# Attention stage: scores in three pairs of banks, value sums in one bank, projection through the guests' bank

**Trace summary.** The page is one execution under the profiler, slowest core; times in us unless marked ns, Lnnn a source line. Parts: engine busy times, 40 slices in busy tenths (PEclk is TensorE's granted clock), DMA queues, the critical chain, the costliest instruction groups (busy, mean ns, idle before and its releaser), DMA issues. The chain is left out here.

```text
span 1280.3 us, 16229 instructions
## 1 busy us (share of the span) xinstructions
PE 1075.5 (84%) x5850; PEld 383.4 (30%) x5850; DVE 809.3 (63%) x1180; ACT 946.0 (74%) x888; POOL 341.3 (27%) x230
## 2 busy tenths in 40 slices
PE   4656877778779996656998999989998998899996
PEld 3222333333234443222222222222222222234443
DVE  5688999898756664753465466547564443266554
ACT  4676756575368885216988998888988999987884
POOL 3015768676511211321142003300231000001110
PEclk9777999898879998776999999989998999999999
DMA  3001001110011110001110111111110111101112
GB/s 105 10 1 49 34 33 49 35 48 33 1 34 34 34 34 0 1 1 34 24 28 9 24 23 22 26 26 26 25 26 9 42 26 26 44 7 34 34 34 66
DMA packets 24208, 36.73 MB, mean 29 GB/s; under 512 B 7362, under 2 KB 11970, under 8 KB 24130
## 3 DMA queue, kind: packets, MB, share of 16 engines
q1 hardware_dynamic: 24130, 35.71, 10.3%
HBM read 16.82 MB, written 6.29 MB: 18 GB/s over the span
## 5 line engine op out<-in xcount | busy, mean ns | idle before, releaser
L2089 ACT ACTIVATE att_prob<-score_s_ps 128x1536 f32<-128x1536 f32 (+1 forms) x410 | 477.6, 1241 | 56.9 <-PE score_s_ps L1890 54.3
L1905 PE MATMUL score_o_ps<-att_prob,att_va 128*32 128x512 f32 x2048 | 279.3, 618 | 0.0
L1890 PE MATMUL score_s_ps<-att_q_st,att_k_st 32*128 32x512 f16 x1024 | 156.7, 393 | 41.8 <-ACT att_prob L2089 30.9
L741 POOL TENSOR_TENSOR scan_hc<-scan_state,scan_c_rep 128x1024 f32<-128x1024 f32 x64 | 152.4, 2397 | 69.9 <-DVE scan_state L698 69.7
L698 DVE TENSOR_TENSOR_SCAN scan_state<-scan_decay,scan_drive_ps 128x1024 f32<-128x1024 f32 x64 | 143.2, 2271 | 0.8 <-POOL scan_hc L741 0.8
L348 PE MATMUL scan_y_ps<-scan_hc,all_ident 128*128 128x512 f32 x256 | 131.1, 639 | 8.6 <-DVE scan_y_sb L717 6.5
L676 ACT ACTIVATE scan_c_rep<-scan_c_ps 128x1024 f32<-128x1024 f32 x64 | 65.4, 1022 | 84.4 <-PE scan_c_ps L348 84.3
L1890 PEld LDWEIGHTS score_s_ps<-att_q_st,att_k_st 32*128 32x128 f16 x1024 | 37.2, 91 | 254.1 <-ACT att_prob L2089 187.5
L1852 POOL TENSOR_TENSOR guest_qm<-guest_mem,guest_q_sb 128x512 f32<-128x512 f32 x48 | 61.2, 1278 | 189.7 <-DVE guest_mem L2201 170.9
L691 DVE TENSOR_TENSOR scan_drive_ps<-scan_drive_ps,ssm_du_t 128x1024 f32<-128x1024 f32 x64 | 77.5, 1220 | 14.7 <-PE scan_drive_ps L348 14.6
L348 PE MATMUL scan_drive_ps<-ssm_bc,ssm_sel 96*128 96x512 bf16 x128 | 40.8, 402 | 48.8 <-DVE scan_state L698 39.0
(11 more groups left out here) (313 smaller groups left out, 1710.1 us busy)
## 6 DMA issues: line engine op xcount, KB each, us to landing
ffn_w_sel<-w_split SPq DMA_DIRECT2D x16, 512.0 KB, 3.3
w_split<-scan_w_parts SPq DMA_DIRECT2D x8, 512.0 KB, 2.9
att_q_st<-hv_part SPq DMA_DIRECT2D x64, 64.0 KB, 2.1
att_k_st<-hv_part SPq DMA_DIRECT2D x64, 64.0 KB, 2.1
ln_x_half<-in_x SPq DMA_DIRECT2D x8, 256.0 KB, 2.7
scan_w_raw<-in_w1e SPq DMA_DIRECT2D x8, 256.0 KB, 3.3
scan_w_raw<-in_w2e SPq DMA_DIRECT2D x8, 256.0 KB, 3.5
out<-store_out SPq DMA_DIRECT2D x8, 256.0 KB, 2.6
```

What stands on the lines that cost most here:

```text
L741: pool.tensor_tensor(hc[:, n % 4, :], state[:, n % 2, :], c_rep[:, n % 4, :], ALU.mult).then_inc(weighed.sem, 1)
L1890: last = pe.matmul(s_ps[e % 2][:, k, :], k_st[rows, g % 2, kc * P:(kc + 1) * P], q_st[rows, g % 2, HALVES[half]], start=True, stop=True)
L1905: last = pe.matmul(o_ps[half][32 * j:32 * j + 32, :], va[:, g % 2, kc, j, :], prob[:, (GH * v + j) % RING, :], start=kc == 0, stop=kc == K ...
L2089: act.activation(prob[:, first % RING:first % RING + k, :], s_ps[e % 2][:, 0:k, :], ACT.Exp).then_inc(exped.sem, 1)
```

**Starting point.**

| | before |
|---|---|
| median of three runs | 1280.29 us (1277.09 to 1282.15) |
| profiled execution | 1282.18 us, span 1280.3 us, mean granted clock 0.931 |
| attention scores, first to last start | 587.4 to 1127.3 us |
| busy over the whole span | PE 84%, ScalarE 74%, VectorE 63%, GpSimd 27% |
| 587 to 723 us | PE 129.3, VectorE 68.5, ScalarE 120.9 us busy, clock 0.94 |
| 723 to 858 us | PE 128.9, VectorE 79.6, ScalarE 119.5 us busy, clock 0.97 |
| 858 to 993 us | PE 126.5, VectorE 76.1, ScalarE 118.6 us busy, clock 0.97 |
| 993 to 1128 us | PE 120.2, VectorE 53.6, ScalarE 129.9 us busy, clock 1.00 |
| exponentials (page) | 410, 477.6 us busy; idle before them 56.9 us, 54.3 of it until scores were ready |
| value matmuls (page) | 2048, 279.3 us busy |
| score matmuls (page) | 1024, 156.7 us busy; idle before them 41.8 us, 30.9 of it until an exponential was done |

**Computes.**

```python
_, hs = jax.lax.scan(step, M0, xs)          # M = g M + k v ;  h = q M
Hseq = hs.transpose(1, 0, 2, 3).reshape(Bx, Tx, C)
Q = _lin(Hseq, Wq, bq)...; K = _lin(Hseq, Wk, bk)...; V = _lin(x, Wv, bv)...
Q = _l2norm(Q)
K = _l2norm(K)
scores = jnp.einsum('bhqd,bhkd->bhqk', Q, K) * jax.nn.softplus(temp)
attn = jax.nn.softmax(scores, axis=-1)
out = jnp.einsum('bhqk,bhkd->bhqd', attn, V).transpose(0, 2, 1, 3).reshape(Bx, Tx, C)
return _lin(out, Wo, bo)
```

**Modification.** Every group now has two tiles. The scores go into three slots of two banks each, so that the scores of group e wait for the exponential of group e-3 in place of e-2, and the ring has 16 tiles. The value sums of both halves share one bank: the first key block of a half waits for the copy of the half before, and the values stand two groups behind the exponential of their last tile, three for the first key block of a half. The output projection of a batch goes through b_ps, at groups 26 and 30 of the next batch. A batch has 128 groups in place of about 102, and the tables of the guest work are spread over them anew.

```diff
--- before.py
+++ after.py
@@ -1727,34 +1727,34 @@
 
 
     nc = t.nc
-    WIDE, CYCLE, BEHIND, RING = (3, 2), 5, 2, 15
+    WIDE, SLOTS, RING = 2, 3, 16
     U = 2 * KC
     W = G * U
     V = B * W
     TILES = GH * V
     PIECES = 8
-    DIVIDE_AT, PROJECT_AT = range(5, 5 + PIECES), (12, 14)
-    TURN_X_AT, NORMAL_AT, TURN_Z_AT = (0, 7), (3, 10), (5, 12)
-    MAKE_AT = range(14, 30, 2)
-    GATE_AT, OPEN_AT = (19, 27), (22, 30)
+    DIVIDE_AT, PROJECT_AT = range(10, 26, 2), (26, 30)
+    TURN_X_AT, NORMAL_AT, TURN_Z_AT = (0, 8), (4, 12), (6, 14)
+    MAKE_AT = (16, 18, 20, 22, 34, 36, 38, 40)
+    GATE_AT, OPEN_AT = (21, 39), (24, 42)
     UNITS = 2 * HD
-    UNIT_AT = tuple(31 + 5 * w // 2 for w in range(10)) + (57, 59, 63, 65, 69, 71)
-    SUM_AT = (55, 75)
-    PROJECT_QK_AT = (61, 67, 77, 79)
-    REDUCE_AT = (64, 70, 80, 82)
-    ROOT_AT, RECIPROCAL_AT, SCALE_AT, TURN_QK_AT = 83, 85, (86, 86, 87, 87), (88, 90, 92, 94)
+    UNIT_AT = (42, 45, 48, 51, 54, 57, 60, 63, 66, 69, 75, 77, 82, 85, 90, 92)
+    SUM_AT = (72, 97)
+    PROJECT_QK_AT = (80, 88, 100, 102)
+    REDUCE_AT = (83, 91, 103, 105)
+    ROOT_AT, RECIPROCAL_AT, SCALE_AT, TURN_QK_AT = 106, 108, (109, 109, 110, 110), (111, 113, 115, 117)
 
     def tiles_of(e):
-        start = e // 2 * CYCLE + e % 2 * WIDE[0]
-        return range(min(start, TILES), min(start + WIDE[e % 2], TILES))
+        return range(e * WIDE, (e + 1) * WIDE)
 
     def group_of(tile):
-        return tile // CYCLE * 2 + (tile % CYCLE >= WIDE[0])
+        return tile // WIDE
 
     GROUPS = group_of(TILES - 1) + 1
 
-    def closes(e):
-        return (tiles_of(e)[-1] + 1) // GH > tiles_of(e)[0] // GH
+    def value_at(v):
+
+        return group_of(GH * v + GH - 1) + 2 + (v > 0 and v % KC == 0)
 
     OPENING = [group_of(GH * W * n) for n in range(B)]
 
@@ -1763,9 +1763,9 @@
         return (n + 1, e - OPENING[n]) if n + 1 < B else (None, None)
 
 
-    PREPARED_AT = (3, 33, 63)
-    TURN_AT, NORM_AT, TAKE_AT = (0, 7), (3, 10), (5, 12)
-    SCORE_AT, TANH_AT, SPREAD_AT = 14, 16, 18
+    PREPARED_AT = (2, 36, 74)
+    TURN_AT, NORM_AT, TAKE_AT = (0, 8), (4, 12), (6, 14)
+    SCORE_AT, TANH_AT, SPREAD_AT = 16, 19, 22
 
     def prepared(e):
         x = e - OPENING[B - 1]
@@ -1797,21 +1797,18 @@
         unit = qm[:, 0:4, :].rearrange("p i (a c) -> p i a c", c=P)
         b_ps = q.ps("b_ps", [P, HALF])
         with Stage(nc, "score") as a:
-            s_ps = [a.ps(f"s_ps{k}", [P, WIDE[k], HALF]) for k in range(2)]
-            o_ps = [a.ps(f"o_ps{k}", [P, HALF]) for k in range(2)]
+            s_ps = [a.ps(f"s_ps{k}", [P, WIDE, HALF]) for k in range(SLOTS)]
+            o_ps = a.ps("o_ps", [P, HALF])
 
         f = q.part("ffn")
         prep = Preparation(t, f, b_ps, z_tok, B)
         net = Networks(t, f, prep, B)
-        h0_ps = f.ps("h_ps0", [P, T])
-        rest_ps = f.ps("rest_ps", [P, HALF])
-        h1_ps = f.ps("h_ps1", [P, T])
-        net.h_ps, net.o_ps = (h0_ps, h1_ps), f.ps("o_ps", [P, T])
+        net.h_ps, net.o_ps = [f.ps(f"h_ps{k}", [P, T]) for k in range(2)], f.ps("o_ps", [P, T])
         blank = q.sem("blank")
         valued = q.count("valued", G)
-        scored, exped = q.count("scored"), q.count("exped", 1, 2)
+        scored, exped = q.count("scored"), q.count("exped", 1, SLOTS)
         used = q.count("used")
-        out_done = q.count("out_done", 2 * G, 2)
+        out_done = q.count("out_done", 2 * G)
         moved, last_moved = q.sem("moved"), q.sem("last_moved")
         inverted, normed = q.count("inverted", PIECES), q.count("normed", PIECES)
         projected, added = q.count("projected", 2), q.count("added", 2)
@@ -1879,7 +1876,7 @@
             def _(pe):
 
                 def scores(e):
-                    pe.wait_ge(exped.sem, exped.before(e, 0, 2))
+                    pe.wait_ge(exped.sem, exped.before(e, 0, SLOTS))
                     for k, tile in enumerate(tiles_of(e)):
                         v, j = divmod(tile, GH)
                         g, u = divmod(v, U)
@@ -1887,7 +1884,7 @@
                         if u == 0 and j == 0:
                             pe.wait_ge(stacked[g % 2], (g // 2 + 1) * STACK_MOVES)
                         rows = slice(32 * j, 32 * j + 32)
-                        last = pe.matmul(s_ps[e % 2][:, k, :], k_st[rows, g % 2, kc * P:(kc + 1) * P],
+                        last = pe.matmul(s_ps[e % SLOTS][:, k, :], k_st[rows, g % 2, kc * P:(kc + 1) * P],
                                          q_st[rows, g % 2, HALVES[half]], start=True, stop=True)
                     last.then_inc(scored.sem, 1)
 
@@ -1896,13 +1893,11 @@
                     half, kc = divmod(u, KC)
                     if u == 0:
                         pe.wait_ge(valued.sem, valued.at(0, g))
-                    if kc == 0:
-                        pe.wait_ge(out_done.sem, out_done.before(0, g * 2 + half, 2))
-                    if u == 0 and g > G and g % G == 1:
-                        pe.wait_ge(added.sem, added.at(g // G - 1, 1))
+                    if kc == 0 and v:
+                        pe.wait_ge(out_done.sem, out_done.at(0, g * 2 + half - 1))
                     pe.wait_ge(exped.sem, exped.at(group_of(GH * v + GH - 1)))
                     for j in range(GH):
-                        last = pe.matmul(o_ps[half][32 * j:32 * j + 32, :], va[:, g % 2, kc, j, :],
+                        last = pe.matmul(o_ps[32 * j:32 * j + 32, :], va[:, g % 2, kc, j, :],
                                          prob[:, (GH * v + j) % RING, :], start=kc == 0, stop=kc == KC - 1)
                     last.then_inc(used.sem, 1)
 
@@ -1910,11 +1905,11 @@
                     pe.wait_ge(normed.sem, normed.at(i, PIECES // 2 * (h + 1) - 1))
                     if h:
                         pe.wait_ge(added.sem, added.at(i, 0))
-                    elif i < B - 1:
-                        pe.wait_ge(out_done.sem, out_done.at(0, 2 * G * (i + 1)))
+                    elif i < B - 2:
+                        pe.wait_ge(copied.sem, copied.at(i + 1, 3))
                     else:
-                        pe.wait_ge(exped.sem, exped.at(GROUPS - 2))
-                    pe.matmul((o_ps[0] if i < B - 1 else rest_ps)[:, :], t.wo[:, :], att[:, HALVES[h]], start=True,
+                        pe.wait_ge(prep.gate_steps.sem, prep.gate_steps.at((0, B - 2)[i - (B - 2)], 6))
+                    pe.matmul(b_ps[:, :], t.wo[:, :], att[:, HALVES[h]], start=True,
                               stop=True).then_inc(projected.sem, 1)
 
                 def turn_x(n, h):
@@ -1945,6 +1940,8 @@
                         pe.wait_ge(z_rest.sem, z_rest.at(n - 1, 1))
                     else:
                         pe.wait_ge(copied.sem, copied.at(n - 1, p - 1))
+                    if p == 4 and n > 1:
+                        pe.wait_ge(added.sem, added.at(n - 2, 1))
                     if x < 3:
                         w = RET_MATS.index(("wsk", "wg", "wsq")[x])
                         last = parts(b_ps[:, :], t.ret_hi[:, w, :], t.ret_lo[:, w, :], z_hi[:, HALVES[h]], z_lo[:, HALVES[h]])
@@ -2018,25 +2015,24 @@
                         turn_qk(n, TURN_QK_AT.index(x))
 
                 done = 0
-                for e in range(GROUPS + BEHIND):
+                for e in range(GROUPS + 2):
                     if e < GROUPS:
                         scores(e)
-                    while done < V and group_of(GH * done + GH - 1) <= e - BEHIND:
+                    while done < V and value_at(done) <= e:
                         values(done)
                         done += 1
-                    if e < GROUPS and closes(e):
-                        v = tiles_of(e)[0] // GH
-                        if v >= W and v % W in PROJECT_AT:
-                            project(v // W - 1, PROJECT_AT.index(v % W))
                     if e < GROUPS:
+                        i, x = divmod(e, GROUPS // B)
+                        if i and x in PROJECT_AT:
+                            project(i - 1, PROJECT_AT.index(x))
                         n, x = guest(e)
                         if n:
                             entertain(n, x)
                         b, y = prepared(e)
                         if b == 0 and y == 0:
                             pe.wait_ge(lo_done.sem, lo_done.at(B - 2, 3))
-                        if b == B - 2 and y == 0:
-                            pe.wait_ge(added.sem, added.at(b, 1))
+                        if b == 1 and y == 0:
+                            pe.wait_ge(added.sem, added.at(B - 2, 1))
                         if y in TURN_AT:
                             prep.turn_x(pe, b, TURN_AT.index(y))
                         if y in TAKE_AT:
@@ -2046,14 +2042,14 @@
                         if y == SPREAD_AT:
                             prep.spread_shares(pe, b)
                     else:
-                        pe.wait_ge(exped.sem, exped.at(e - BEHIND))
+                        pe.wait_ge(exped.sem, exped.at(e - 2))
```

(36 more changed lines are left out.)

**Effect.** About level: a run takes 0.35% more time than it did.

| | before | after |
|---|---|---|
| median, 20 runs each on the same chip | 1278.81 us | 1283.62 us |
| ratio to before, 95% interval | | 1.0035, 1.0021 to 1.0049 |
| profiled execution, span, granted clock | 1282.18, 1280.3, 0.931 | 1287.26, 1285.4, 0.929 |
| attention stage, first to last start of the score matmuls | 539.9 us | 542.8 us |
| exponentials: busy + idle before them | 477.6 + 56.9 = 534.5 us | 487.5 + 51.1 = 538.6 us |

The account below looks back on a forecast made before the run. ScalarE and TensorE were taken as both nearly full in the attention stage; ScalarE's terms 471, 14, 10 and 15 us gave 510 us, 31 less than 541. With the rest unchanged, it predicted 1250 us, range 1230 to 1277.

Parts of the forecast that it names:

- exponentials at their back-to-back price: Attention stage, ScalarE: a pair of tiles costs 0.92 us, so 512 exponentials make 471 us.
- ScalarE's other instructions: Attention stage: ScalarE's tables, gates and roots, 14 us of the 510 us sum.
- 10 us for the start: Attention stage: 10 us added to the 510 us sum for the start.
- 15 us of waits: Attention stage: about 15 us of ScalarE's waits left, part of the 510 us sum.
- a third slot gives the scores two exponentials' time, so most of the 54.3 us of waits should go: Attention stage: scores get two exponentials, 1.84 us, instead of one; most of ScalarE's 54.3 us waiting for scores should go.
- the price of the groups of two: Attention stage, ScalarE: 512 exponentials of 1024 columns take 471 us against 465 for 205 of each width, 6 us more.
- its rival: Attention stage: TensorE is the true limit, 102 more score groups add 33 us, kernel about 1290 us; slower given 0.10.
- few waits for the copy out of the single bank: Attention stage: the single bank for value sums has three groups for its copy, so few waits there; no size given.
- may overlap: Attention stage, TensorE: two adjacent score groups use four different row groups and may overlap; no size given.
- the rest of the kernel would stay: Outside the attention stage: no change in time.
- both engines are nearly full in the attention stage: Attention stage: exponentials on ScalarE and matmuls on TensorE both nearly full, each waiting for the other.

**Why the prediction was wrong.**

The forecast was 1250 us, 29 less than measured before, in a range of 1230 to 1277; the kernel took 1283.6 us.

The forecast added up ScalarE's time in the attention stage: exponentials at their back-to-back price, ScalarE's other instructions, 10 us for the start and 15 us of waits. Beside it what ScalarE did over the quarters of the stage (541 us before, 546 us after), in us:

| ScalarE in the attention stage | forecast | before | after |
|---|---|---|---|
| exponentials, busy | 471 | 477.6 | 487.5 |
| its other instructions | 14 | 11.3 | 11.3 |
| idle (start and waits) | 10 + 15 | 52.1 | 47.2 |
| sum | 510 | 541.0 | 546.0 |

Two terms failed. The step "a third slot gives the scores two exponentials' time, so most of the 54.3 us of waits should go" left 15 us; 47.5 us stayed. And the exponentials took 16.5 us more than their 471. (The page's 54.3 and 47.5 us both include 5.9 us before the first exponential of the stage, most of which lies ahead of the quarters.)

**Main cause: the price of the groups of two was put at 6 us, and it is about 22 us.** With groups of two and their tables for the guest work, but two slots, two value banks and the projection in its old place, the kernel was 1.75% slower than before (1.57 to 1.93), 22 us. The share of the new tables in it was not measured. The step that failed took only ScalarE's price, and that from exponentials back to back. It fell short on both engines:

- TensorE: a group of scores costs it 0.32 us from start to start for two tiles or for three, because matmuls on different row groups run together. 512 groups in place of 410 took the score matmuls from 156.7 to 179.0 us busy. The prediction named this as its rival, with 33 us, put the kernel it would give at only 1290 us, and left it out of its sum.
- ScalarE: the exponentials' busy time rose by 14.8 us (477.6 to 492.4), not 6. The sum took them all at the back-to-back price, which gave 465 us for the kernel before, where the page had 477.6. The price of 0.92 us for two tiles holds only where the next exponential is ready early. After a wait one costs its whole 1.02 us. The Trainium skill, ScalarE: Activation LUTs, section What ACT_TABLE_LOAD costs, has back-to-back activations overlap by about 93 ns; here the starts lie 0.904 us apart where exponentials recorded at about 1.02 us run without a wait, so the overlap was about 0.12 us. The idle time before them rose too, by 8.3 us.

**The single value bank and the projection through the guests' bank cost about 8 to 10 us more; why is open.** With those, their places in the program, and two slots, the kernel was 2.54% slower than before (2.12 to 2.96), against 1.75% for the groups of two without them; the stage took 570.5 us against 562.6. Which part of it costs the time was not separated, and the interval of the difference reaches from 4 to 16 us. The prediction expected few waits for the copy out of the single bank, and there it was right: TensorE's value sums waited for that copy 4 times, 1.2 us in all, in the changed kernel. The profile's line for this wait (what ended it, us, times):

```profile
  DVE att_o_sb L2121: 1.2, 4
```

**The third slot paid 28 us, but not as described.** The prediction had it take the waits from 54.3 to 15 us, 39 us less. With two slots in use the changed kernel took 2.54% more than before, with three 0.35% more: 28 us. ScalarE's waits for scores went from 69.7 to 47.5 us, and its exponentials from 493.1 to 487.5 us busy, as more of them run back to back. One reason is less work on TensorE, and not only earlier work: adjacent groups of two now run together on four row groups (136 times, 22 times with two slots), and the score matmuls' busy time fell from 180.8 to 143.6 us. The prediction had said that adjacent groups "may overlap"; they do. How much of the 28 us is this overlap and how much is the room to run ahead was not separated. Together: about 22 and 10 us were paid and 28 came back, which leaves the 4.5 us that the kernel is slower.

**Why 47 us of waits stayed.** A slot lets TensorE run ahead only where it has time to. In a stretch with guest work a key block took 1.97 us on a TensorE with hardly a gap, and 1.81 us would be enough for ScalarE; leaving out a third of the matmuls of the memory's products, 15 us of TensorE's time, made the kernel 8.5 us faster. The in-order wait at the value sums had looked like the cause, since 37.9 us of TensorE's idle time stand there. Moving the value sums one and two groups back removed this wait almost wholly (to 0.1 and 1.1 us) and made the kernel 2 and 6 us faster, the first within the noise. It was a small part.

The account of ScalarE adds it up, exponentials' busy time and the idle time before them in us:

| kernel | busy | idle | sum | against before | kernel's ratio |
|---|---|---|---|---|---|
| before | 477.6 | 56.9 | 534.5 | | 1 |
| groups of two, with their tables | 492.4 | 65.2 | 557.6 | +23.1 | 1.0175 |
| and one value bank, projection through the guests' bank | 493.1 | 72.5 | 565.6 | +31.1 | 1.0254 |
| and the third slot: the change | 487.5 | 51.1 | 538.6 | +4.1 | 1.0035 |
| and value sums two groups later | 486.0 | 44.8 | 530.8 | -3.7 | 0.9985 |

What was right: that the rest of the kernel would stay, that both engines are nearly full in the attention stage, and that a third slot is worth some 30 us. It was bought with smaller groups and a shared value bank, at a little more than its own price.

**What to carry to other kernels.**

When buffers are split into smaller ones to have more of them, price the smaller piece on every engine that handles it: here the score matmuls cost TensorE the same 0.32 us for two tiles as for three. Take an instruction's price back to back only if the sum also shows that it will run back to back; else take its whole length. And a wait that the profile puts before an operation is not the gain from removing it: the 37.9 us before the value sums were worth 6 us, between two engines that were both nearly full.

**What the runs showed of the hardware.**

Score matmuls from two separate groups, each behind its own wait, still run together if the second wait is already met: 0.39 us for four matmuls on four row groups, as for two. With two slots, where the second group waited for its own exponential, the pair cost 0.55 and 0.32 us from start to start in the last batch. More slots thus took TensorE time away, and didn't only move it: 180.8 us busy with two slots, 143.6 us with three, for the same 1024 matmuls.
